# Softmax over heads: where the maximum is subtracted, and by which engine

**Profiler page.** How to read it: one execution, slowest core, us unless ns; L and a number is a source line. 1 busy time by engine, 2 the same in 40 slices (tenths; PEclk the granted TensorE clock), 3 DMA queues, 4 the chain that set the end, 5 groups by cost and what they waited for, 6 DMA issues and landing times.

```text
span 1535.0 us, 25961 instructions
## 1 busy us (share of the span) xinstructions
PE 1340.3 (87%) x9318; PEld 844.7 (55%) x9319; DVE 832.1 (54%) x1625; ACT 504.0 (33%) x1074; POOL 509.4 (33%) x568
## 2 busy tenths in 40 slices
PE   6999999999974999999999589999998339999970
PEld 3666666666652555555555356666665225666640
DVE  5566666626654000000000679999999585555536
ACT  2334333331211222222222143444444014444430
POOL 4232221301002111111110625666665035555540
PEclk9999999999976999999999799999998559999995
DMA  8200000003062000000010810100010502222236
GB/s 272 77 24 19 19 19 19 11 13 122 12 222 101 24 24 24 24 21 27 21 27 11 269 58 20 30 21 21 21 32 5 183 10 66 79 79 79 75 81 191
DMA packets 62413, 94.10 MB, mean 61 GB/s; under 512 B 6672, under 2 KB 43352, under 8 KB 62352
## 3 DMA queue, kind: packets, MB, share of 16 engines
q1 hardware_dynamic: 53040, 67.81, 14.0%
q0 software_dynamic: 9312, 25.44, 5.5%
HBM read 75.59 MB, written 17.63 MB: 61 GB/s over the span
## 4 chain that ended last, share of the span: by engine, by line
PE 62%; DVE 25%; issue 4%; DMA 3%; SPq 2%; ACT 1%; POOL 1%; DVEq 0%; POOLq 0%; ACTq 0%
PE PS L2004 8%; PE PS L1795 7%; PE PS L1807 7%; PE PS L1836 7%; DVE head_max L1325 5%; DVE head_sum L1304 5%; DVE arena L1332 4%; PE PS L1523 3%; PE PS L1685 3%; PE PS L1438 3%; PE PS L1449 3%; PE PS L1673 2%; PE PS L1584 2%; PE PS L1544 2%; PE PS L1537 2%
## 5 line engine op out<-in xcount | busy, mean ns | idle before, releaser
L515 POOL TENSOR_TENSOR arena<-arena,head_sum 121x800 f32<-121x800 f32 (+1 forms) x96 | 146.9, 1552 | 127.4 <-DVE head_sum L1309 127.4
L369 POOL DMA_INDIRECT work<-tokens,token_of_row x97 | 94.5, 975 | 274.2 <-PE PS L1782 258.9
L1251 DVE TENSOR_TENSOR work<-work,PS 128x512 f32<-128x512 f32 x32 | 22.0, 688 | 233.3 <-PE PS L1807 233.3
L966 DVE TENSOR_REDUCE neg_max<-PS 100x2 f32<-100x722 f32 x128 | 114.7, 907 | 53.6 <-PE PS L1523 52.6
L376 POOL DMA_INDIRECT pairs_y<-work,pair_of_row x97 | 96.0, 990 | 142.6 <-ACT work L744 141.7
L1795 PE MATMUL PS<-arena,work 128*128 x516 | 130.5, 385 | 0.0
L2004 PE MATMUL PS<-arena,work 128*128 x260 | 125.7, 606 | 0.0
L1807 PE MATMUL PS<-arena,work 128*128 x256 | 121.5, 596 | 0.0
L1836 PE MATMUL PS<-arena,work 128*128 x256 | 115.1, 592 | 0.0
L1523 PE MATMUL PS<-arena 32*100 32x361 f32 x512 | 107.4, 498 | 2.4 <-DVE neg_max L966 1.8
L1438 PE MATMUL PS<-arena 128*128 128x361 f32 x256 | 93.9, 501 | 16.2 <-DMA arena<-in_L_xattn_wk 7.8
(11 more groups left out here) (278 smaller groups left out, 2487.5 us busy)
## 6 DMA issues: line engine op xcount, KB each, us to landing
arena<-in_L_ffn_w SPq DMA_DIRECT2D x40, 512.0 KB, 8.3
arena<-in_ctx_t SPq DMA_DIRECT2D x32, 361.0 KB, 3.0
arena<-in_L_ffn_wg SPq DMA_DIRECT2D x8, 1024.0 KB, 8.3
arena<-pairs_y SPq DMA_DIRECT2D x8, 800.0 KB
arena<-in_L_ffn_w SPq DMA_DIRECT2D x16, 256.0 KB, 8.4
tokens<-arena SPq DMA_DIRECT2D x8, 400.0 KB
work<-pairs_y SPq DMA_DIRECT2D x16, 200.0 KB
arena<-in_L_xattn_w SPq DMA_DIRECT2D x2, 1024.0 KB, 10.1
```

The costliest lines, as they stand in the source:

```text
L515: nc.gpsimd.tensor_tensor(e, e, r.to_broadcast([kn, TQ // 2, H]), ALU.mult).then_inc(sem("p_done1"), 1)
L966: nc.vector.tensor_reduce(NMX4[0:TQ, 2 * (a % 2):2 * (a % 2) + 2, a // 2], PS[0:TQ, 2 * (a % 2):2 * (a % 2) + 2, 0:NK], axis=AX.X, op=ALU. ...
```

**Old kernel.**

- time, median of 3 (lowest to highest): 1535.52 us (1530.61 to 1536.92)
- the profiled execution: its time, its span: 1536.87 us, 1535.0 us
- PE, DVE, ACT, POOL busy, share of the span: 87%, 54%, 33%, 33%
- chain that ended last: PE, DVE, issue: 62%, 25%, 4%
- in that chain: the maximum, the sum over heads, the subtractions: 5%, 5%, 4%

**Computes.**

```python
Qh, Kh, Vh = (split_heads(Q), split_heads(K), split_heads(V))
scale = 1.0 / jnp.sqrt(jnp.float32(HEAD_DIM))
energy = jnp.einsum('bhqd,bhkd->bhqk', Qh, Kh) * scale
attn = jax.nn.softmax(energy, axis=1)
out = jnp.einsum('bhqk,bhkd->bhqd', attn, Vh)
out = out.transpose(0, 2, 1, 3).reshape(b, -1, D_MODEL)
return out @ Wo_w.T + Wo_b
```

**Modification.** DVE subtracts the maximum in banks 0 and 1 only. ACT copies banks 2 and 3 to SBUF as they are, as soon as the maximum is there, which frees the banks; GpSimd subtracts the maximum in SBUF, and ACT takes the exponential in two halves. PE does no part of it, and goes through the banks in the order 0, 2, 3, 1. The maximum has two buffers, the second where the negated identity was.

```diff
 # GpSimd
+            def minus_max1(b, ch):
+                kn = KCH[ch][1]
+                n = 3 * b + ch
+                pool.wait_ge(sem("copied1"), n + 1)
+                e = EH[ch][0:kn, :, 8:H]
+                m = MXH[(b + ch) % 2][0:kn].unsqueeze(2)
+                nc.gpsimd.tensor_tensor(e, e, m.to_broadcast([kn, TQ, 8]), ALU.subtract).then_inc(
+                    sem("psub_done1"), 1)
             def head_weights(b, par, wait, more):
                 for ch, (k0, kn) in enumerate(KCH):
+                    if ch < 2:
+                        minus_max1(b, ch + 1)
+                    elif b < NT - 1:
+                        minus_max1(b + 1, 0)
...
+            minus_max1(0, 0)
             for b in range(NT):
                 head_weights(b, b % 2, True, b + 2 < NT)
 # ScalarE
-                    act.wait_ge(sem("neg_done1"), 3 * b + ch + 1)
-                    nc.scalar.activation(EH[ch][0:kn, :, 12:16], PS[0:kn, 3, 0:N4].rearrange("p (h t) -> p t h", h=QUAD),
-                                         ACT.Exp).then_inc(sem("psum_exp1"), 1)
+                    act.wait_ge(sem("hmax_done1"), 3 * b + ch + 1)
+                    nc.scalar.activation(EH[ch][0:kn, :, 8:16].rearrange("p t (a h) -> p t a h", a=2),
+                                         PS[0:kn, 2:4, 0:N4].rearrange("p a (h t) -> p t a h", h=QUAD),
+                                         ACT.Identity).then_inc(sem("copied1"), 1)
                     if ch == 2 and te is not None:
                         logit_copy(te)
-                    act.wait_ge(sem("sub_done1"), 9 * b + 3 * ch + 3)
-                    e = EH[ch][0:kn, :, 0:12]
+                    act.wait_ge(sem("sub_done1"), 6 * b + 2 * ch + 2)
+                    e = EH[ch][0:kn, :, 0:8]
+                    nc.scalar.activation(e, e, ACT.Exp).then_inc(sem("exp_done1"), 1)
+                    act.wait_ge(sem("psub_done1"), 3 * b + ch + 1)
+                    e = EH[ch][0:kn, :, 8:H]
                     nc.scalar.activation(e, e, ACT.Exp).then_inc(sem("exp_done1"), 1)
 # VectorE
-                    nc.vector.tensor_reduce(MXH[0:kn], s4.rearrange("p a h t -> p t a h"), axis=AX.XY,
+                    mx = MXH[(par + c) % 2][0:kn]
+                    if c == 2 or not first:
+                        dve.wait_ge(sem("psub_done1"), n - 1)
+                    nc.vector.tensor_reduce(mx, s4.rearrange("p a h t -> p t a h"), axis=AX.XY,
                                             op=ALU.max).then_inc(sem("hmax_done1"), 1)
...
-                    for bk in range(3):
+                    for bk in range(2):
 # TensorE
-                    for bk in range(4):
+                    for bk in (0, 2, 3, 1):
                         if k == 0 and (c or not first):
-                            if bk < 3:
-                                pe.wait_ge(sem("sub_done1"), 3 * n - 2 + bk)
-                            else:
-                                pe.wait_ge(sem("psum_exp1"), n)
+                            if bk < 2:
+                                pe.wait_ge(sem("sub_done1"), 2 * n - 1 + bk)
+                            elif bk == 2:
+                                pe.wait_ge(sem("copied1"), n)
...
-                for bk in (3,):
-                    ins = mm(PS[0:kn, bk, 0:N4].rearrange("p (h t) -> p h t", h=QUAD), NEG[0:kn, 0:kn],
-                             MXH[0:kn].unsqueeze(1).to_broadcast([kn, QUAD, TQ]), start=False, stop=True,
-                             skip_group_check=True)
-                ins.then_inc(sem("neg_done1"), 1)
...
-                    minus_max1(b, c)
```

More of the change, by code:

```diff
@@ L106, in build @@
         AT = sb("attn_t", [P, 2, KD * TQ])
-        MXH = sb("head_max", [P, TQ])
+        MX0 = sb("head_max", [P, TQ])
         SMH = sb("head_sum", [P, 3, TQ])
@@ L165, in build @@
         ONE3 = OHX[:, 3, :]
-        NEG = ar(A_BC + 3 * D, P)
+        MXH = [MX0, ar(A_BC + 3 * D, TQ)]
         EH = [ar(A_E + 1600 * i, TQ, H) for i in range(3)]
@@ L500, in _ @@
             link(nc.gpsimd.tensor_tensor(w[64:96], w[64:96], br[64:96], ALU.subtract))
-            link(nc.gpsimd.tensor_copy(br[64:96], w[64:96]))
-            nc.gpsimd.tensor_scalar(NEG, IDN, -1.0, None, ALU.mult).then_inc(sem("wo_added1"), 1)
+            nc.gpsimd.tensor_copy(br[64:96], w[64:96]).then_inc(sem("wo_added1"), 1)
+            pool.wait_ge(sem("wo_added1"), 1)
             for q in range(NQ):
                 scale(q, 4 * NT)
+            def minus_max1(b, ch):
[6 more added lines that the diff above has]
+                    sem("psub_done1"), 1)
             def head_weights(b, par, wait, more):
                 for ch, (k0, kn) in enumerate(KCH):
+                    if ch < 2:
+                        minus_max1(b, ch + 1)
+                    elif b < NT - 1:
+                        minus_max1(b + 1, 0)
                     for i in range(2):
@@ L1302, in head_sum @@
                 kn = KCH[c][1]
-                dve.wait_ge(sem("exp_done1"), 3 * b + c + 1)
+                dve.wait_ge(sem("exp_done1"), 6 * b + 2 * c + 2)
                 nc.vector.tensor_reduce(SMH[0:kn, c, :], EH[c][0:kn], axis=AX.X, op=ALU.add).then_inc(
@@ L1329, in attn1 @@
                         dve.wait_ge(sem("pv_done1"), 3 * (b - 1) + c + 1)
-                    for bk in range(3):
+                    for bk in range(2):
                         ins = nc.vector.tensor_tensor(EH[c][0:kn, :, 4 * bk:4 * bk + 4],
                                                       s4[:, bk].rearrange("p h t -> p t h"),
-                                                      MXH[0:kn].unsqueeze(2).to_broadcast([kn, TQ, QUAD]), ALU.subtract)
+                                                      mx.unsqueeze(2).to_broadcast([kn, TQ, QUAD]), ALU.subtract)
                         ins.then_inc(sem("sub_done1"), 1)
@@ L1878, in scores1 @@
                 ins.then_inc(sem("s_done1"), 1)
-            def minus_max1(b, c):
-                kn = KCH[c][1]
-                pe.wait_ge(sem("hmax_done1"), 3 * b + c + 1)
-                for bk in (3,):
-                    ins = mm(PS[0:kn, bk, 0:N4].rearrange("p (h t) -> p h t", h=QUAD), NEG[0:kn, 0:kn],
-                             MXH[0:kn].unsqueeze(1).to_broadcast([kn, QUAD, TQ]), start=False, stop=True,
-                             skip_group_check=True)
-                ins.then_inc(sem("neg_done1"), 1)
             def values1(b, par, c):
@@ L1967, in _ @@
             values1(NT - 1, 1, 0)
-            pe.wait_ge(sem("psum_exp1"), 3 * NT)
+            pe.wait_ge(sem("copied1"), 3 * NT)
             for t, n, bank in [(9, 2, 6), (11, 1, 3)]:
@@ L1981, in _ @@
             wo_proj(1, NT - 1, 1)
-            pe.wait_ge(sem("sub_done1"), 9 * NT)
+            pe.wait_ge(sem("sub_done1"), 6 * NT)
             pe.wait_ge(sem("ln_out"), 5 * NQ + 1)
```

**Estimate beforehand.** The prediction took VectorE to set the pace in layer 1's attention: 24.6 us saved on its subtractions, less 7 us for stalls, leaves 17.6 us gained. It forecast 1518 us, range 1508 to 1533.

**Outcome.** The edit hardly moved the run time (-0.35%).

The kernel takes 1531.39 us (median of 8, 1528.86 to 1533.86) against 1535.07 us for the kernel before, run beside it: ratio 0.9965, 95% interval 0.9949 to 0.998. By this ratio the change saves about 5.4 us, with an interval of 3 to 8 us (the two medians alone differ by 3.7 us), where 17.6 us were forecast.

The account below looks back on a forecast made before the run.

Parts of the forecast that it names:

- the last term of the sum: In layer 1's attention, late key and value evacuations and stalls in tiles with variance work take back an estimated 7 us.
- What the change removes: One of VectorE's three subtractions per chunk goes: 48 x 0.513 = 24.6 us, all on the path; tile 18.48 to 16.9 us.
- VectorE, and not PE, set the pace: In layer 1's attention VectorE sets the pace, busy for 18.05 of a tile's 18.48 us.
- PE should not become the limit: Without the negation matmuls, 2.7 us per tile, PE keeps 15.8 us of work per tile and should not limit.
- ScalarE's added work fits: ScalarE, busy 8.22 us of the tile, gets larger copies and a split exponential: some 3 us more per tile, which fits.
- its way to a slower kernel: In-order round closes once per chunk, stalling 0.78 us in each of 48: about 1548 us; slower by over 0.5%, chance 0.13.
- GpSimd is nearly full: With a 1.55 us subtraction per chunk, GpSimd has 15.4 us per tile on average, 17.2 us in the tile shown.
- The sum over heads needs the late exponential only a chunk later: In layer 1's attention, the sum needs the late exponential only a chunk later, so an ordinary chunk holds its pace.

**Why the prediction was too high in its gain.**

**The main cause.** The step that failed is the last term of the sum, the 7 us taken back for stalls in the tiles with layer-norm work; it was about 16 us. GpSimd was given a subtraction of 1.57 us in each of 48 chunks, which left it too little time for the layer-norm operations that it runs for every four tiles: 2.6 us of variance, 1.9 us of rstd (the reciprocal of the standard deviation) and 2.6 us of factors, in six of the 16 tiles. With just those operations left out, the changed kernel took 1515.91 us, 0.9858 of the kernel before, against 0.9965 with them. Left out of the kernel before, they changed nothing (0.9993). So about 16 us of the gain were lost to work that had been free. The prediction named these stalls and the evacuations behind them, but worked out no price for them: the 7 us rest on no row.

**What the change removes.** That a tile would gain what one subtraction in three costs VectorE was right: tiles without layer-norm work went from about 18.5 to about 17.1 us. The size was a little high, 23.1 us instead of 24.6 us, since the 96 remaining subtractions are busy for 50.7 us. About 1.4 us in each of 16 tiles is 22 us; less the 15.9 us that six tiles gave back it is 6 us, and 5.4 us were measured. That VectorE, and not PE, set the pace is read from rows and not tested alone, as the change takes work off both: PE was busy for 18.45 of 18.48 us before and for 15.30 of 17.20 us after, and VectorE, at 16.67 of 17.20 us, is still nearly full.

**PE should not become the limit.** Right in ordinary tiles. But PE passed GpSimd's delay on: in the longest tile (21.3 us) it waited 2.88 us for a value evacuation, and then its four matmuls took 1.91 us instead of 1.03 us. The granted clock, 1.00 in an undisturbed tile, was 0.50 for the 7.5 us behind that wait, the 1.2 GHz level instead of 2.4 GHz.

**ScalarE's added work fits.** It does: 10.79 us busy in an undisturbed tile of 17.20 us. What counts is what stands behind its wait. In the longest tile ScalarE waited 3.27 us for GpSimd, with the value evacuation and the attention output's evacuation behind that wait; PE had finished the values at 1057.18 us, and their evacuation began at 1061.95 us. The Trainium skill, "TensorE: Matmul & The Clock Gate", gives in the table at its head strict first-in, first-out queues to ScalarE, VectorE and GpSimd; this trace agrees, with those 3.27 us. With key and value evacuations put ahead of the waiting exponential alone the kernel took 1524.65 us, 0.9924 of before; with the attention output's evacuation ahead too, 1521.94 us, 0.989 of before. So moving them gets back some 11 of the 16 us. That is the round of copy, GpSimd, exponential, evacuation and PE that the prediction named as its way to a slower kernel. It closes only in six tiles and not, as that way had it, in every chunk.

**GpSimd is nearly full.** The prediction had a number for this, 17.2 us of work in a tile with layer-norm operations against a pace of 16.9 us, and read it as a few stalls. A tile whose work is more than the pace has no slack to absorb them. Nor was it the fullest tile: the one shown carries the factors, not the variance. In the tile ahead of it, which carries variance and rstd, GpSimd was busy for 13.42 us before, and the three new subtractions make that 18.1 us. With the same operations spread over five chunks, two at a time instead of nine, four and six in a row, the kernel took 1528.95 us, 0.9949 of before, which is not clear of the 0.9965 of the change as it was made: the stall came together in one tile out of four, 20.3 to 21.2 us long.

**The sum over heads needs the late exponential only a chunk later.** That holds in ordinary chunks. With all the evacuations out of the way, VectorE's sum still waited some 1.8 us straight for the exponential in each of the three tiles with the factors. What would get the rest back was not tried: less work on GpSimd in these tiles, or its subtraction put ahead of the layer-norm operations.

**What to carry to other kernels.**

Before giving an idle engine work per chunk, list what else it does in the worst tile, not on average, and compare the sum with the new, shorter pace. Work that was free because its engine waited is free no longer once the waits are filled. And on an engine that runs in order, put what feeds the others ahead of an instruction that waits for the newly loaded engine.

**What the runs showed of the hardware that was not expected.**

A 400-element subtraction on VectorE from PSUM averages 0.570 us when two are in line and 0.568 us when three are, but they overlap: a chunk's three took 1.54 us and its two 1.06 us together, so the third was worth 0.48 us, not 0.51 us. GpSimd's subtraction of 800 elements, 1.57 us, is 1.96 ns for each; VectorE's two of 400 in 1.06 us are 1.33 ns for each. The Trainium skill, "GPSIMD Engine Reference", section 4.1, puts GpSimd at about twice VectorE's time for elementwise work with two inputs; these rows, with VectorE reading from PSUM and GpSimd from SBUF, give 1.5 times. With both in SBUF, in a multiplication with a broadcast operand, it is 1.6 times: VectorE's of 100x1024 elements took 1.23 us, 1.20 ns for each, and GpSimd's of 121x800 took 1.55 us, 1.94 ns for each. The measurement counts here. A power on GpSimd over 100x4 elements takes 1.04 us, where a multiplication of that size takes 0.20 us: the two powers are 2.1 us of the 7.1 us of layer-norm work.
